# Ternary feed-forward: the transform's third level by additions on VectorE, the last 256 columns by TensorE

### What is the reference?

```python
def act_quant(x):                       # per token
    scale = 128 / clip(max(abs(x), axis=-1), EPS)
    return clip(round(x * scale), -128, 127) / scale
def weight_quant(w):                    # ternary
    scale = 1 / clip(mean(abs(w)), EPS)
    return clip(round(w * scale), -1, 1) / scale
def fwht(x):                            # Walsh-Hadamard over 2048, 11 levels
    h = 1
    while h < 2048:
        a, b = halves of each block of 2 * h
        x = stack([a + b, a - b]); h *= 2
    return x / sqrt(2048)
n = layernorm(x)                        # [2048 tokens, 512]
inter = silu(act_quant(n) @ weight_quant(w_gate).T) * (act_quant(n) @ weight_quant(w_up).T)
x = x + act_quant(fwht(inter)) @ weight_quant(w_down).T
```

### Which lines change?

The third level of the transform moves from the sign matrix to the element engines. Quads are taken in pairs: once both are crossed (now into h3), `last_level` adds and subtracts them over 128x2048 elements. VectorE does the sums of all eight pairs and the differences of pairs 2 to 7; GpSimd does the differences of pairs 0 and 1. TensorE then transforms two parts of 256 columns with four matmuls each, in place of 512 columns with eight. Quads 0 to 4 and 15 have their additions on VectorE. GpSimd runs the first two additions of the next even quad ahead of the pair's low halves. LAG goes from 19 to 23, hh and hl hold three pairs, the peaks are taken over 1024 elements at a time, and xn, xq and gscale lose their second buffer.

```diff
-    LAG = 19
+    LAG = 23
     PREPARED_AT = (2, 6, 10, 14)
     HALF = FF // 2
-    VECTOR_BLOCKS = (0, 2, 3)
+    VECTOR_QUADS = (0, 1, 2, 3, 4, CH // NB - 1)
+    POOL_DIFFERENCES = (0, 1)
+    PAIRS = CH // (2 * NB)
...
-        had = sb("had", [P, NA, NA * P], F16)
+        had = sb("had", [P, 2, 2 * P], F16)
...
-        xn = sb("xn", [P, 2, D], F32)
-        xq = sb("xq", [P, 2, D], BF16)
+        xn = sb("xn", [P, D], F32)
+        xq = sb("xq", [P, D], BF16)
...
-        gscale = sb("gscale", [P, 2, G * P], F32)
+        gscale = sb("gscale", [P, G * P], F32)
...
-        h, h2, hb = (sb(n, [P, NB, G * P], F32) for n in ("h", "h2", "hb"))
-        hh, hl = sb("hh", [P, 2, NC_, G * P], F16), sb("hl", [P, 2, NC_, G * P], F16)
-        peak = sb("peak", [P, 2, NB], F32)
+        h, h2 = (sb(n, [P, NB, G * P], F32) for n in ("h", "h2"))
+        h3, hb = (sb(n, [P, 2, NB, G * P], F32) for n in ("h3", "hb"))
+        hh, hl = sb("hh", [P, 3, 2 * NB, G * P], F16), sb("hl", [P, 3, 2 * NB, G * P], F16)
+        peak = sb("peak", [P, 2, 2], F32)
         small = sb("small", [P, 2, 6], F32)
         gmean = sb("gmean", [P, 1], F32)
...
+        normal_rows = lambda k: h3[:, 0, k, :] if k < G else xn[:, :]
+        rounded_rows = lambda k: h2[:, k, :].bitcast(BF16)[:, 0:D] if k < G else xq[:, :]
...
-        HIGH_AT = {NB * A + (6 if A in VECTOR_BLOCKS else 7 if A == 1 else 5): A for A in range(CH // NB)}
+        SUM_AT = {{0: 10, 1: 18, PAIRS - 1: CH + 1}.get(p, 8 * p + 11): p for p in range(PAIRS)}
...
             if step == 0:
                 eng.wait_ge(h_ready, NB * A + NB)
-                need(eng, butterflied, 2 * A)
+                need(eng, crossed, 2 * A)
                 eng.tensor_tensor(h2v[:, :, 0, :], hv[:, :, 0, :], hv[:, :, 1, :], ALU.add).then_inc(paired, 1)
             elif step == 1:
                 eng.tensor_tensor(h2v[:, :, 1, :], hv[:, :, 0, :], hv[:, :, 1, :], ALU.subtract).then_inc(paired, 1)
             elif step == 2:
                 eng.wait_ge(paired, 2 * A + 2)
-                need(eng, low_done, A)
-                eng.tensor_tensor(hb[:, 0:2, :], h2[:, 0:2, :], h2[:, 2:4, :], ALU.add).then_inc(butterflied, 1)
+                need(eng, summed, A // 2)
+                need(eng, differed, A // 2)
+                eng.tensor_tensor(h3[:, A % 2, 0:2, :], h2[:, 0:2, :], h2[:, 2:4, :], ALU.add).then_inc(crossed, 1)
             else:
-                eng.tensor_tensor(hb[:, 2:4, :], h2[:, 0:2, :], h2[:, 2:4, :], ALU.subtract).then_inc(butterflied, 1)
+                eng.tensor_tensor(h3[:, A % 2, 2:4, :], h2[:, 0:2, :], h2[:, 2:4, :], ALU.subtract).then_inc(crossed, 1)
+
+        def last_level(eng, p, part, op, done):
+
+            eng.wait_ge(crossed, 4 * p + 4)
+            need(eng, low_done, 2 * (p - 1) + part + 1)
+            eng.tensor_tensor(hb[:, part, :, :], h3[:, 0, :, :], h3[:, 1, :, :], op).then_inc(done, 1)
+
+        def chunks_of(p, part):
+            return p % 3, slice(NB * part, NB * part + NB)
...
-            pool.tensor_copy(had[:, :, :].rearrange("p a n -> p (a n)"), hb[:, :, :].rearrange("p a n -> p (a n)")).then_inc(had_set, 1)
-            for A in range(CH // NB):
-                if A not in VECTOR_BLOCKS:
-                    for step in range(4):
-                        butterflies(pool, A, step)
-                g, blk = A // NA, slice(NB * (A % NA), NB * (A % NA) + NB)
-                pool.wait_ge(high_done, A + 1)
-                pool.tensor_tensor(hl[:, g % 2, blk, :], hb[:, :, :], hh[:, g % 2, blk, :], ALU.subtract).then_inc(low_done, 1)
+            pool.tensor_copy(had[:, :, :].rearrange("p a n -> p (a n)"), hb[:, 0, 0, :]).then_inc(had_set, 1)
+            for p in range(PAIRS):
+                for A in (2 * p, 2 * p + 1):
+                    if A not in VECTOR_QUADS:
+                        for step in range(4) if A % 2 else (2, 3):
+                            butterflies(pool, A, step)
+                if p in POOL_DIFFERENCES:
+                    last_level(pool, p, 1, ALU.subtract, differed)
+                if 2 * p + 2 < CH // NB and 2 * p + 2 not in VECTOR_QUADS:
+                    for step in range(2):
+                        butterflies(pool, 2 * p + 2, step)
+                for part in range(2):
+                    par, blk = chunks_of(p, part)
+                    pool.wait_ge(high_done, 2 * p + part + 1)
+                    pool.tensor_tensor(hl[:, par, blk, :], hb[:, part, :, :], hh[:, par, blk, :], ALU.subtract).then_inc(low_done, 1)
...
                 if bb == 0:
-                    pe.wait_ge(low_done, NA * g + NA)
+                    pe.wait_ge(low_done, 4 * g + 4)
                 if bb % 2 == 0:
                     need(pe, q_ready, 2 * (i - 1) + bb // 2 + 1)
                 if i == 0:
                     pe.wait_ge(h_ready, NC_)
-                block_products(nc, ps_f[:, bb, :], [(x[:, g % 2, NB * a + bb, tokens(t)], had[:, a, :]) for a in range(NA) for x in (hh, hl)],
-                               True, True).then_inc(f_done, 1)
+                for part in range(2):
+                    last = block_products(nc, ps_f[:, bb, 2 * P * part:2 * P * part + 2 * P],
+                                          [(x[:, (2 * g + a) % 3, NB * part + bb, tokens(t)], had[:, a, :]) for a in range(2) for x in (hh, hl)], True, True)
+                last.then_inc(f_done, 1)
...
-            def high(A):
-                g, blk = A // NA, slice(NB * (A % NA), NB * (A % NA) + NB)
-                act.wait_ge(butterflied, 2 * A + 2)
-                need(act, f_done, NC_ * (g - 1))
-                act.activation(hh[:, g % 2, blk, :], hb[:, :, :], ACT.Copy).then_inc(high_done, 1)
+            def high(p, part):
+                par, blk = chunks_of(p, part)
+                act.wait_ge((summed, differed)[part], p + 1)
+                if p >= 3:
+                    act.wait_ge(f_done, NC_ * ((p - 3) // 2 + 1))
+                act.activation(hh[:, par, blk, :], hb[:, part, :, :], ACT.Copy).then_inc(high_done, 1)
...
-                if n in HIGH_AT:
-                    high(HIGH_AT[n])
+                if n - 1 in SUM_AT:
+                    high(SUM_AT[n - 1], 0)
+                    high(SUM_AT[n - 1], 1)
...
-                dve.tensor_scalar(gscale[:, g % 2, :], ps_misc[:, :], gmean[:, :], None, ALU.mult).then_inc(gs_ready, 1)
+                dve.tensor_scalar(gscale[:, :], ps_misc[:, :], gmean[:, :], None, ALU.mult).then_inc(gs_ready, 1)
...
-            def peak_of(i, bb):
-
-                dve.wait_ge(f_done, NB * i + bb + 1)
-                dve.tensor_reduce(peak[:, i % 2, bb:bb + 1], ps_f[:, bb, :], AX.X, ALU.max, apply_absolute_value=True).then_inc(peaked, 1)
+            def peak_of(i, half):
+
+                dve.wait_ge(f_done, NB * i + 2 * half + 2)
+                dve.tensor_reduce(peak[:, i % 2, half:half + 1], ps_f[:, 2 * half:2 * half + 2, :].rearrange("p a n -> p (a n)"), AX.X, ALU.max,
+                                  apply_absolute_value=True).then_inc(peaked, 1)
...
                 if s == 1:
+                    peak_of(i, 0)
+                if s == 2:
                     peak_of(i, 1)
-                if s == 2:
...
-                if s == 0:
-                    peak_of(i, 0)
-                if s == 1:
-                    peak_of(i, 2)
...
-                if n // NB - 1 in VECTOR_BLOCKS and n % NB < 2:
+                if n // NB - 1 in VECTOR_QUADS and n % NB < 2:
                     for step in (0, 1) if n % NB == 0 else (2, 3):
                         butterflies(dve, n // NB - 1, step)
                 if s == 2:
                     quantise_half(i, 1)
+                if n in SUM_AT:
+                    last_level(dve, SUM_AT[n], 0, ALU.add, summed)
+                    if SUM_AT[n] not in POOL_DIFFERENCES:
+                        last_level(dve, SUM_AT[n], 1, ALU.subtract, differed)
...
-    h4 = np.array([[1, 1, 1, 1], [1, -1, 1, -1], [1, 1, -1, -1], [1, -1, -1, 1]])
-    arr["had"] = np.concatenate([np.kron(h4[k:k + 1], h1) for k in range(4)], axis=1).astype(np.float32)
+    arr["had"] = np.concatenate([np.kron(np.array([[1, sign]]), h1) for sign in (1, -1)], axis=1).astype(np.float32)
```

More of the change, by code:

```diff
@@ L1254, in ternary_ffn @@
         (const_in, const_set, had_set, shifted, normed, amax_step, amax_ready, x_rounded, xq_ready, diag_ready, x_tposed, xT_kept, spread, gs_ready,
-         g_done, u_done, gate_scaled, silued, h_ready, paired, butterflied, high_done, low_done, f_done, peaked, peak_step, scale_ready, rounded,
+         g_done, u_done, gate_scaled, silued, h_ready, paired, crossed, summed, differed, high_done, low_done, f_done, peaked, peak_step, scale_ready, rounded,
          q_ready, q_tposed, qT_kept, y_done, y_added, nothing_set, lower_cleared) = (sem(n) for n in (
              "const_in const_set had_set shifted normed amax_step amax_ready x_rounded xq_ready diag_ready x_tposed xT_kept spread gs_ready "
```

(35 more changed lines are left out.)

### What does the profiler show before the change?

How to read it: one execution, slowest core, us unless ns; L and a number is a source line. 1 busy time by engine, 2 the same in 40 slices (tenths; PEclk the granted TensorE clock), 3 DMA queues, 4 the chain that set the end, 5 groups by cost and what they waited for, 6 DMA issues and landing times. The chain is left out here.

```text
span 2342.4 us, 35447 instructions
## 1 busy us (share of the span) xinstructions
PE 2002.7 (85%) x12000; PEld 776.3 (33%) x12000; DVE 1519.6 (65%) x2412; ACT 1272.8 (54%) x1901; POOL 1344.5 (57%) x887
## 2 busy tenths in 40 slices
PE   3999999999999966999884898998996539999970
PEld 1222222222222222444441222232321535666640
DVE  5555555555555557676556777877873876777758
ACT  2576666687777554554421665666665424545520
POOL 2687878887888754666704222232321657888850
PEclk8999999999999988999995999999998559999985
DMA  3122222122222047000003133322330236777738
GB/s 104 33 66 74 68 69 65 43 69 74 64 69 60 20 120 204 1 1 1 1 1 78 38 61 63 65 49 57 61 60 13 74 95 192 218 231 219 231 129 344
DMA packets 164968, 204.19 MB, mean 87 GB/s; under 512 B 40892, under 2 KB 112956, under 8 KB 162632
## 3 DMA queue, kind: packets, MB, share of 16 engines
q1 hardware_dynamic: 143832, 163.27, 25.0%
q0 software_dynamic: 15360, 33.60, 4.6%
q10 hardware_dynamic: 5616, 5.32, 0.7%
HBM read 158.75 MB, written 59.85 MB: 93 GB/s over the span
## 5 line engine op out<-in xcount | busy, mean ns | idle before, releaser
L700 DVE TENSOR_REDUCE a_negmax<-a_ps_max 128x2 f32<-128x1024 f32 x256 | 312.1, 1219 | 213.4 <-PE a_ps_max L477 213.4
L1158 DVE TENSOR_REDUCE a_negmax<-a_ps_max 128x1 f32<-128x512 f32 x512 | 328.3, 680 | 104.6 <-PE a_ps_max L999 104.0
L1105 ACT ACTIVATE a_probs<-a_ps_st 128x512 f32<-128x512 f32 x512 | 276.4, 597 | 166.5 <-PE a_ps_st L1026 166.3
L618 ACT ACTIVATE a_probs<-a_ps_st 128x1024 f32<-128x1024 f32 x256 | 262.4, 1025 | 163.9 <-PE a_ps_st L497 163.9
L430 POOL TENSOR_TENSOR a_added_up<-a_added_up,a_probs 128x1024 f32<-128x1024 f32 x128 | 301.7, 2357 | 10.1 <-ACT a_probs L618 7.8
L508 PE MATMUL a_ps_o<-a_probs,a_values 128*64 128x512 f32 x1024 | 276.2, 618 | 0.0
L430 POOL TENSOR_TENSOR a_added_up<-a_probs 128x1024 f32<-128x1024 f32 x64 | 150.5, 2352 | 152.6 <-ACT a_probs L618 152.5
L999 PE MATMUL a_ps_max<-a_k_st,a_q_st 96*128 96x512 f16 x512 | 204.2, 400 | 32.2 <-issue 27.2
L1026 PE MATMUL a_ps_st<-a_q_st,a_k_st 97*128 97x512 f16 x512 | 198.1, 391 | 1.4 <-ACT a_probs L1105 1.3
L43 PE MATMUL s_gu<-s_xT,m_gu_h 128*128 128x384 f16 x768 | 188.5, 328 | 1.9 <-DVE s_xT L2352 1.9
L954 POOL TENSOR_TENSOR a_heads_out<-a_plain,a_inverse 128x512 f32<-128x512 f32 x32 | 40.8, 1275 | 252.3 <-DMA a_inverse<-a_dram_inverse 252.3
(11 more groups left out here) (451 smaller groups left out, 4378.7 us busy)
## 6 DMA issues: line engine op xcount, KB each, us to landing
m_raw<-in_guT SPq DMA_DIRECT2D x32, 768.0 KB, 4.8
m_y_tok<-f_nothing SPq DMA_DIRECT2D x16, 1024.0 KB, 10.1
c_yg<-m_y_tok SPq DMA_DIRECT2D x16, 1024.0 KB, 8.0
a_inverse<-a_dram_inverse SPq DMA_DIRECT2D x124, 128.0 KB, 3.0
a_ctx_in<-in_ctx SPq DMA_DIRECT2D x32, 256.0 KB, 3.2
a_w_raw<-in_wgT SPq DMA_DIRECT2D x32, 256.0 KB, 3.0
a_w_raw<-in_wuT SPq DMA_DIRECT2D x32, 256.0 KB, 3.1
a_w_raw<-in_wdT SPq DMA_DIRECT2D x32, 256.0 KB, 2.8
```

The source lines that it names most:

```text
L618: act.activation(probs[:, s % RING, :, :], ps_st[:, :, :], ACT.Exp).then_inc(exped, 1)
L700: dve.tensor_reduce(negmax[:, v % 2, :, i % KD], ps_max[:, :, :], AX.X, ALU.max, negate=True).then_inc(maxed, 1)
L1105: act.activation(probs[:, s // HG % 3, s % HG, :], ps_st[:, s % BANKS, :], ACT.Exp, scale=DH1 ** -0.5).then_inc(exped, 1)
L1158: dve.tensor_reduce(negmax[:, g % 2, at:at + 1], ps_max[:, i % BANKS, :], AX.X, ALU.max, negate=True).then_inc(maxed, 1)
```

### What were the times without the change?

| | before |
|---|---|
| three timed runs | 2341.09 us median, 2338.83 to 2343.42 |
| profiled execution | 2344.23 us, span 2342.4 us |
| PE busy | 2002.7 us, 85% |
| DVE busy | 1519.6 us, 65% |
| ACT busy | 1272.8 us, 54% |
| POOL busy | 1344.5 us, 57% |
| low halves, POOL f_hl 128x2048 | x16, 65.7 us, 4105 ns each |
| transform, PE f_f<-f_had 128*128 128x512 | x256 with hh and x256 with hl |
| peak, DVE f_peak 128x1<-128x512 | x64, 44.2 us, 690 ns each |

### What was predicted before the run?

The prediction took GpSimd's period near 34 us, 17.2 us a tile, plus blocking, to set the middle at 18.2 us a tile. Fill 72, middle 187 and drain 70 made about 329 us, 2309 us in all, range 2292 to 2328.

### What happened to the run time?

New time over old: 1.0097, so slower.

| | before | after |
|---|---|---|
| three timed runs, median | 2341.09 us | 2364.04 us (2362.06 to 2365.5) |
| ratio to before | | 1.0097, 95% interval 1.0074 to 1.012 |
| span of the profiled execution | 2342.4 us | 2362.1 us |
| fill, first gate product to first transform | 64.7 us, 19 slots | 96.0 us, 23 slots |
| middle, to the last gate or up matmul | 218.1 us, 45 slots | 215.4 us, 41 slots |

The change made the kernel slower by 23 us. The feed-forward itself took 30.1 us more: the fill 31.3 us more, the middle 2.7 us less, the drain 1.5 us more. In this pair of profiles 9.5 us came back behind it, in code that the change does not touch.

What follows compares the result with a forecast made beforehand.

Steps and rivals of the forecast that it cites:

- forecast of 329 us for the feed-forward: Whole ternary feed-forward: fill, middle and drain together fall from 361 us to about 329 us, 32 us less.
- The fill was forecast at 72 us: Up to the first transform: 23 slots with five quads and two sums on VectorE, about 72 us, 7 us more.
- The middle was forecast at 187 us: Slots where gate, up, transform and down products share TensorE: 41 slots at 18.2 us a tile, 187 us.
- VectorE's term: Middle: VectorE's own 13.5 us a tile plus about 2.2 us for the last level, so 15.7 us.
- The other road of the prediction: Middle: GpSimd's additions and waits give a period near 34 us, 17.2 us a tile; blocking could add 5 us a pair.
- One figure of the prediction: Middle, TensorE: half-width products save 3.45 us a tile, leaving about 15.1 us of work.
- The drain was forecast at 70 us: After the middle: a tile takes 10.7 us, two more tiles run before the last group; about 70 us, 8 less.
- The strongest way to the other side: VectorE and GpSimd block each other, TensorE idles, its clock halves: 22 us a tile, 2362 us; slower given chance 0.04.

### Why was the prediction wrong?

The prediction was 2309 us, faster by 32 us; measured were 2364 us, slower by 23 us, ratio 1.0097.

- The main cause of the loss is that, in the fill, VectorE's additions were held up by GpSimd. The fill took 96.0 us in 23 slots, where the kernel before took 64.7 in 19. Six VectorE additions with both inputs in SBUF ran while GpSimd was in an instruction, and took 28.2 us instead of 9.4. With GpSimd's work in the fill cut to 32 of 512 columns, and VectorE's left whole, the fill took 71.5 us, 24.5 us less: 18.9 us in VectorE's instructions, the rest in its waits. The remaining 6.8 us over the kernel before go with four more slots and two more quads of additions. In the timed ratio that run stood at 1.0044, about 12 us less than the changed kernel, with 8 us lost ahead of the fill to the memsets that it needs.
- That accounts for the loss and not for the missing gain. With the overlap out of the fill the feed-forward still took 363.9 us, 4.7 more than before the change. The gain was to come from the middle, and there a slot took 5.25 us, where it took 4.85 before and 4.56 were forecast (18.2 us a tile). TensorE had less to do, but VectorE became the bound.
- Against the forecast of 329 us for the feed-forward, which took 389.3, the middle is off by 28.4 us, the fill by 24.0 and the drain by 7.9. The three are taken in turn.
- The fill was forecast at 72 us. The step that failed is that it was summed from undisturbed durations, though a row for exactly this case lay there, an op of 1.2 us that took 5.08 us. It was used for the middle alone. That the fill without overlap took 71.5 us, next to the 72 forecast, is not shown to be more than luck: the prediction gives no working for its 7 us more, and VectorE's busy time in the fill grew by 15.0 us (50.5 to 65.5) while its idle time fell from 14.2 to 6.0.
- The page "SBUF — State Buffer" of the Trainium skill, section "Who interferes with whom", says that a VectorE instruction with two SBUF inputs contends with a GpSimd instruction that reads SBUF, and that in such contention one engine blocks fully instead of both sharing the bandwidth. The traces agree: an addition of 128 elements a partition took 3.63 us beside GpSimd's 4.52 us instruction. Sum, chunk addition, difference and chunk subtraction took turns in 8.8 us (1030.49 to 1039.32).
- The middle was forecast at 187 us, 18.2 us a tile, and took 215.4, 21.9 us a tile in its long part. That TensorE's share would fall was right: 256-column matmuls start 0.11 us apart where 512-column ones took 0.21. The step that failed is VectorE's term, 15.7 us a tile. It counted work and no waits. In one pair of tiles VectorE's sequence has 27.7 us of other work (27 were forecast), 6.6 us of sum and difference (4.4 plus 2.2 of overlap, inside the forecast), and 9.5 us of waits, 7.5 for ScalarE and 2.0 for GpSimd.
- Part of these waits was there before: in the middle of the kernel before VectorE waited 22.4 us for ScalarE and GpSimd, about 4 us in eight slots. But it also waited 37.0 us for TensorE's transforms there, so a delay of VectorE had room. The changed kernel has more of the waits for both (the longest for the rounding is 2.7 us instead of 0.4, for GpSimd 3.9 instead of 0.6), and no such room. Two runs show that they are paid: moving ScalarE's high halves ahead of a silu took 2.3 us off a pair, and reordering VectorE's own instructions 1.2 us off the first pairs, with no work taken away. Both together took 2.9 us off and brought a slot of the middle to 4.89 us. The rest of the 9.5 us was not taken out in a run, so that all of it is paid is argued and not shown. With sum and difference cut to 32 columns a pair lost 4.0 us, but GpSimd's additions beside them lost as much, so that run does not tell the two engines apart.
- The other road of the prediction, a period of about 34 us set by GpSimd's additions, with up to 5 us a pair for blocking on top, does not bind. GpSimd waits 8.7 us for VectorE once a pair, and only 1.3 to 2.0 us of VectorE's waits in each 43.8 us pair are for GpSimd.
- One figure of the prediction does not follow from the 19.4 us a tile beside it: less 3.45 us that leaves 15.9 us of TensorE work and not 15.1. It fits TensorE's busy time over the whole middle, 209.44 us for 45 slots or 18.6 us a tile. The forecast time does not use it.
- The drain was forecast at 70 us and took 77.9. The 10.7 us for a tile was right (10.79 from 1219.28 to 1230.07 us). A wait at the head of the drain was missing from the sum: ScalarE's last high halves waited 7.97 us for the transforms of tile 11, which still read the buffer that they write, three pairs deep. This was read in the trace and not tried.
- The strongest way to the other side was named well (both engines block each other, TensorE idles, its clock halves, 2362 us), and was given a chance of 0.04. That its 2362 us lies next to the 2364 measured is luck: it has 226 us for the middle, which took 215.4, and 80 us for the fill, which took 96.0, and blocking, by which it explains 22 us a tile, was 2.2 us of a 43.8 us pair. The 9.5 us that came back behind the feed-forward are not in it either.
- The clock had a part in it, which no run separates. TensorE's granted clock was 0.78 in the fill, where it was 0.90 before the change and 0.94 without the overlap, and 0.92 in the middle, where it had been 0.99. After 6.03 us without work the next four matmuls took 1.89 us, the lower level of 1.2 GHz. The page "TensorE: Matmul & The Clock Gate" of the Trainium skill, section "Part 1: The HAM clock gate (the "warmup" mystery)", lists 1.2 GHz for an idle array and 2.4 GHz for a busy one, and rows of four matmuls in 1.03 and in 1.89 us agree.

What remains open: behind the feed-forward the changed kernel needed 1102.9 us and the kernel before 1112.4, with the same code. Six further kernels with that code lay between 1100.5 and 1110.7 us in one profile each. The attention layer behind it ran at a granted clock of 0.91 and 1.00 in its two parts in place of 0.90 and 0.98, and its second part took 208.1 us in place of 214.7. Why was not looked into, and it makes single timed ratios weaker than stage lengths here.

### What carries over to other kernels?

Before work moves from a bound engine to one with 30% idle time, add up the receiver's sequence with its waits in it: idle time between dependent instructions is no room once that engine is the bound. Where both inputs of a VectorE op are in SBUF, lay GpSimd's instructions of the same stretch beside it and sum the two as if they ran on one engine. A short stage such as a fill has its own bound and deserves its own sum. And where a change moves slots from one stage to another, compare stages by the slot: here a middle 2.7 us shorter was one whose slots took 0.4 us longer.

### What did the runs show of the hardware that was not expected?

- Blocking hit small and large alike: 128 elements a partition waited until GpSimd's 128x2048 instruction had ended, 3.63 us.
- Queued instructions of both engines took turns, one each, rather than one engine going through: VectorE's sum, GpSimd's 4.32 us, VectorE's difference, GpSimd's 4.38 us, where 2.2 and 2.35 us are the undisturbed durations.
- GpSimd's memsets, 8.7 us without an SBUF input, held up two VectorE tensor_scalar instructions from SBUF to SBUF to 9.70 us together (857.05 to 866.75), where the two took 1.09 us without these memsets. That was in the kernel whose fill was freed of GpSimd, and it cost 8 us ahead of the first gate product.
